# DLRM tower on eight cores: bounded gathers with offsets added by GpSimd, constants loaded in eight pieces, wider products

**Profiler page.** How to read it: one execution, slowest core, us unless ns; L and a number is a source line. 1 busy time by engine, 2 the same in 40 slices (tenths; PEclk the granted TensorE clock), 3 DMA queues, 4 the chain that set the end, 5 groups by cost and what they waited for, 6 DMA issues and landing times.

```text
span 156.1 us, 2173 instructions; the slowest of 8 cores (92.4 to 156.1 us)
## 1 busy us (share of the span) xinstructions
PE 64.3 (41%) x920; PEld 48.3 (31%) x920; DVE 33.2 (21%) x98; ACT 24.8 (16%) x72; POOL 60.8 (39%) x68
## 2 busy tenths in 40 slices
PE   0070520000200100000000006988997999798974
PEld 0050410000100000000000004765875687567762
DVE  1010000000000000000001011274457344747461
ACT  3010000001000000000001002241454233433531
POOL 2777777777777777777750000000000000000000
PEclk9999999999999999999999999999999999999999
DMA  3859963333433343333430000000000000000000
GB/s 34 207 125 231 307 169 119 101 101 113 112 112 101 101 113 114 108 101 103 112 117 4 0 0 0 4 0 4 0 4 2 0 4 2 4 0 0 4 4 0
DMA packets 3948, 10.69 MB, mean 68 GB/s; under 512 B 1377, under 2 KB 1506, under 8 KB 3810
## 3 DMA queue, kind: packets, MB, share of 16 engines
q0 software_dynamic: 3072, 8.39, 19.2%
q1 hardware_dynamic: 866, 2.16, 5.5%
HBM read 10.54 MB, written 0.00 MB: 68 GB/s over the span
## 4 chain that ended last, share of the span: by engine, by line
another core or an unknown queue 51%; PE 27%; DVE 12%; issue 7%; DMA 1%; ACT 0%; DVEq 0%
PE gp L308 10%; PE xp L289 7%; DVE rows_t L481 4%; PE mlp L328 4%; DVE square L497 3%; DVE dots L488 3%; PE mlp L358 2%; DMA places_sb<-places 1%; PE mlp L340 1%; DVE feat L509 1%; PE gp L328 1%; PE mlp L347 0%; DVE feat_t L519 0%; PE mlp L368 0%
## 5 line engine op out<-in xcount | busy, mean ns | idle before, releaser
L274 POOL DMA_INDIRECT rows<-table,row_of x64 | 60.6, 948 | 19.6 <-issue 17.0
L308 PE MATMUL gp<-rows_t 128*64 128x64 f32 x512 | 26.7, 245 | 61.2 <-DVE rows_t L481 31.0
L308 PEld LDWEIGHTS gp<-rows_t 128*64 128x64 f32 x512 | 20.8, 152 | 68.9 <-issue 33.6
L289 PE MATMUL xp<-ident,rows 128*128 128x128 f32 x128 | 24.0, 316 | 25.3 <-issue 16.5
L488 DVE COPY dots<-gp 32x128 f32<-32x128 f32 (+2 forms) x34 | 9.7, 285 | 91.0 <-remote 73.0
L289 PEld LDWEIGHTS xp<-ident,rows 128*128 128x128 f32 x128 | 15.9, 158 | 29.6 <-issue 27.6
L424 ACT COPY rows_t<-xp 128x512 f32<-128x512 f32 (+1 forms) x17 | 9.7, 573 | 67.6 <-remote 39.3
L431 ACT COPY dots<-gp 32x128 f32<-32x128 f32 (+2 forms) x34 | 8.5, 249 | 53.3 <-remote 46.0
L481 DVE COPY rows_t<-xp 128x512 f32<-128x512 f32 (+1 forms) x16 | 10.8, 675 | 16.6 <-issue 7.7
L328 PE MATMUL mlp<-w_sb,feat_t 128*64 128x256 f32 (+1 forms) x80 | 6.9, 341 | 1.6 <-DVE feat_t L519 1.6
L497 DVE STREAM_TRANSPOSE square<-dots 128x256 f32<-128x256 f32 x10 | 5.6, 603 | 0.5
(11 more groups left out here) (33 smaller groups left out, 15.3 us busy)
## 6 DMA issues: line engine op xcount, KB each, us to landing
rows<-table,row_of POOLq DMA_INDIRECT x64
w_sb<-w SPq DMA_DIRECT2D x1, 1024.0 KB
w_sb<-w SPq DMA_DIRECT2D x1, 512.0 KB
small_sb<-small SPq DMA_DIRECT2D x1, 432.0 KB, 4.4
ident<-eye SPq DMA_DIRECT2D x1, 64.0 KB, 3.4
cap_dense<-dense SPq DMA_DIRECT2D x1, 40.5 KB, 3.4
places_sb<-places SPq DMA_DIRECT2D x1, 32.5 KB, 1.8
y<-y_row SPq DMA_DIRECT2D x1, 1.0 KB
```

Source lines behind the costliest of these rows:

```text
L274: pool.indirect_dma_start(out=rows[:, g, :], out_offset=None, in_=table[:, :], in_offset=bass.IndirectOffsetOnAxis(ap=row_of[:, g:g + 1].b ...
L289: done = nc.tensor.transpose(xp[u % NXP][:, h, c, :], rows[:, first + h, c * P:(c + 1) * P], ident[:, :])
L308: done = nc.tensor.matmul(gp[r % 2][q:q + PAIR, at:at + PAIR], x, x, start=(c == 0), stop=(c == NCHUNK - 1))
```

**Starting point.**

- median of 3 runs: 158.04 us (157.85 to 158.05)
- profiled execution, span of the slowest core (core 3): 156.1 us
- same execution, fastest core (core 7): 92.4 us
- PE busy (core 3): 64.3 us, 41%
- DVE, ACT busy: 33.2 us, 24.8 us
- POOL busy: 60.8 us, 39%
- DMA: 10.69 MB, of it 8.39 MB by the gathers

**Task.**

```python
e = jnp.stack([tbl_0[ids[:, 0]], ..., tbl_31[ids[:, 31]]], axis=1)   # [2048, 32, 256], float32
dots = jnp.einsum('bnd,bmd->bnm', e, e)                              # 32 x 32 for each sample
z = dots[:, iu, ju]                                                  # the 496 pairs i < j
h = jnp.concatenate([z, dense_ctx], axis=1)                          # 496 + 16 = 512
h = jnp.maximum(h @ W_top1 + b_top1, 0.0)                            # 512 x 512
h = jnp.maximum(h @ W_top2 + b_top2, 0.0)                            # 512 x 256
y = h @ W_top3                                                       # 256 x 1
```

**Change tried.**

- GpSimd adds the table starts itself, one group's column at a time, each just ahead of that group's gather; before, VectorE did it once for all.
- From the sixth gather on, GpSimd waits until TensorE has transposed the group five back (`AHEAD = 5`). `transposed` and `gathered` now count groups, not units.
- Ids, identity matrix and dense features come in one DMA. All other constants, W1 and W2 too, are one array, loaded in 8 DMAs of 16 partitions each, behind the gathers 1, 5, 9, ... 29; TensorE waits for them ahead of the first layer 1.
- The products of the rows are 128x128 blocks, except in the last batch, where they stay 64x64.
- The first two batches (128 samples) pass the layers together, as one part; the bias of layer 1 is then added by ScalarE with the Relu. The other parts are single batches, as before.

```diff
 SIZES = (16, 16, 16, 8, 8)
+PARTS = ((0, 1), (2,), (3,), (4,))
+AHEAD = 5
+LOAD_BEHIND = (1, 5, 9, 13, 17, 21, 25, 29)
...
-BEFORE_DOTS = {"pick": 2, "score": 10}
-AFTER_DOTS = {"turn": 0, "features": 4, "layer1": 4, "flip": 6, "layer2": 8, "layer3": 12}
+BATCH_BEFORE_DOTS = {"pick": 2}
+BATCH_AFTER_DOTS = {"turn": 0, "features": 4}
...
+PART_BEFORE_DOTS = {"score": 12}
+PART_AFTER_DOTS = {"layer1a": 4, "layer1b": 6, "flip": 8, "layer2": 10, "layer3": 14}
+TILED_BEFORE_DOTS = {"score": 10}
+TILED_AFTER_DOTS = {"layer1a": 4, "layer1b": 4, "flip": 6, "layer2": 8, "layer3": 12}
...
         @block.sync
         def _(sp):
-            sp.dma_start(places_sb[:, :], places).then_inc(places_loaded, 16)
-            sp.dma_start(ident[:, :], eye).then_inc(eye_loaded, 16)
-            sp.dma_start(cap_dense[:, :], dense).then_inc(dense_loaded, 16)
-            sp.dma_start(small_sb[:, :], small).then_inc(small_loaded, 16)
-
-            sp.wait_ge(gathered[1], 16 * UNIT)
-            sp.dma_start(w1_sb[:, :, :], w1).then_inc(w1_loaded, 16)
-            sp.dma_start(w2_sb[:, :, :], w2).then_inc(w2_loaded, 16)
-            sp.wait_ge(y_ready, nbatch)
+            sp.dma_start(early_sb[:, :], early).then_inc(early_loaded, 16)
+            for i, g in enumerate(LOAD_BEHIND):
+
+                part = slice(i * P // len(LOAD_BEHIND), (i + 1) * P // len(LOAD_BEHIND))
+                sp.wait_ge(gathered[g], 16)
+                sp.dma_start(consts_sb[part, :], consts[part, :]).then_inc(consts_loaded, 16)
+            sp.wait_ge(y_ready, npart)
...
         @block.gpsimd
         def _(pool):
-            pool.wait_ge(row_of_ready, 1)
-            for u, (first, n) in enumerate(units):
-                for g in range(first, first + n):
-                    pool.indirect_dma_start(
-                        out=rows[:, g, :], out_offset=None, in_=table[:, :],
-                        in_offset=bass.IndirectOffsetOnAxis(ap=row_of[:, g:g + 1].bitcast(uint32), axis=0),
-                    ).then_inc(gathered[u], 16)
+            pool.wait_ge(early_loaded, 16)
+            for g in range(ngroup):
+                if g >= AHEAD:
+
+                    pool.wait_ge(transposed, g - AHEAD + 1)
+                nc.gpsimd.tensor_tensor(row_of[:, g:g + 1], places_sb[:, g:g + 1], places_sb[:, ngroup:],
+                                        ALU.add).then_inc(row_of_ready, 1)
+                pool.wait_ge(row_of_ready, g + 1)
+                pool.indirect_dma_start(
+                    out=rows[:, g, :], out_offset=None, in_=table[:, :],
+                    in_offset=bass.IndirectOffsetOnAxis(ap=row_of[:, g:g + 1].bitcast(uint32), axis=0),
+                ).then_inc(gathered[g], 16)
...
                 first, n = units[u]
-                pe.wait_ge(gathered[u], 16 * n)
                 if u >= NXP:
 
                     rows_t_taken(pe, u - NXP)
                 for h in range(n):
+                    pe.wait_ge(gathered[first + h], 16)
                     for c in range(NCHUNK):
                         done = nc.tensor.transpose(xp[u % NXP][:, h, c, :], rows[:, first + h, c * P:(c + 1) * P],
                                                    ident[:, :])
-                done.then_inc(transposed, 1)
+                    done.then_inc(transposed, 1)
...
                 for g in range(first, first + n):
 
+                    step = PAIR if batch_of[g] == last else P
                     for c in range(NCHUNK):
-                        for q in range(0, P, PAIR):
-                            x = rows_t[:, g % RING, c, q:q + PAIR]
+                        for q in range(0, P, step):
+                            x = rows_t[:, g % RING, c, q:q + step]
                             at = (g - start) * P + q
-                            done = nc.tensor.matmul(gp[r % 2][q:q + PAIR, at:at + PAIR], x, x,
+                            done = nc.tensor.matmul(gp[r % 2][q:q + step, at:at + step], x, x,
                                                     start=(c == 0), stop=(c == NCHUNK - 1))
...
-            dve.wait_ge(places_loaded, 16)
-            nc.vector.tensor_tensor(row_of[:, :], places_sb[:, 0:ngroup],
-                                    places_sb[:, ngroup:].broadcast_to([P, ngroup]), ALU.add).then_inc(row_of_ready, 1)
```

More of the change, by code:

```diff
@@ L72, in batches, with part_ranges @@
     return [(sum(SIZES[:b]), n) for b, n in enumerate(SIZES)]
-def small_sizes():
-    return sorted({n * NSLOT for n in SIZES})
+def part_ranges():
+    starts = [first for first, n in batches()]
+    return [(starts[p[0]], sum(SIZES[b] for b in p)) for p in PARTS]
 def plan(ngroup):
@@ L86, in plan, with stages_at @@
     ends = [first + n for first, n in batches()]
-    last = len(ends) - 1
-    def stages_at(unit, follow, follow_late):
+    part_ends = [first + n for first, n in part_ranges()]
+    last, last_part = len(ends) - 1, len(part_ends) - 1
+    def stages_at(unit, of_batch, of_late_batch, of_part, of_tiled_part):
         first, n = unit
-        return [(stage, b) for b in range(last) for stage, after in (follow if b < last - 1 else follow_late).items()
-                if first < ends[b] + after <= first + n]
+        at = [(stage, b) for b in range(last)
+              for stage, after in (of_batch if b < last - 1 else of_late_batch).items()
+              if first < ends[b] + after <= first + n]
+        at += [(stage, p) for p in range(last_part - 1)
+               for stage, after in (of_part if len(PARTS[p]) > 1 else of_tiled_part).items()
+               if first < part_ends[p] + after <= first + n]
+        return at
     stages = []
@@ L98, in plan, with dlrm_tower @@
         stages.append(("rows", u))
-        stages += stages_at(unit, BEFORE_DOTS, LATE_BEFORE_DOTS)
+        stages += stages_at(unit, BATCH_BEFORE_DOTS, LATE_BATCH_BEFORE_DOTS, PART_BEFORE_DOTS,
+                            TILED_BEFORE_DOTS)
         stages += [("dots", w) for w in (u - 1, u) if w >= 0 and (sum(units[w]) in ends) == (w == u)]
-        stages += stages_at(unit, AFTER_DOTS, LATE_AFTER_DOTS)
-    stages.append(("finish", last))
+        stages += stages_at(unit, BATCH_AFTER_DOTS, LATE_BATCH_AFTER_DOTS, PART_AFTER_DOTS,
+                            TILED_AFTER_DOTS)
+    stages.append(("finish", last_part))
     return units, rounds, stages
-def dlrm_tower(nc, places, table, dense, w1, w2, small, eye, out):
+def dlrm_tower(nc, early, table, consts, out):
     fp32 = mybir.dt.float32
@@ L111, in dlrm_tower @@
     ACT = mybir.ActivationFunctionType
-    ngroup = places.shape[1] - 1
+    ncap = 1 + len(SIZES) * NROW
+    ngroup = early.shape[1] - 1 - P - ncap
     units, rounds, stages = plan(ngroup)
@@ L117, in dlrm_tower @@
     last = nbatch - 1
-    K1, nhid1 = w1.shape[1:]
+    K1, nhid1, nhid2 = NHID
     M1 = nhid1 // P
-    nhid2 = w2.shape[2]
     NHALF = K1 // NCLASS
     assert NHALF == 2 and NROW == NDENSE
-    samples = [n * NSLOT for first, n in batch]
-    tiles = [P // s for s in samples]
+    part = part_ranges()
+    npart = len(part)
+    last_part = npart - 1
+    part_of = {b: p for p, of in enumerate(PARTS) for b in of}
+    samples = [n * NSLOT for first, n in part]
+    tiles = [P // n for n in samples]
     outs1 = [nhid1 // t for t in tiles]
     outs2 = [nhid2 // t for t in tiles]
+    assert all(n * t == P for n, t in zip(samples, tiles))
     NXP = 2
@@ L143, in sem @@
             return ctx.enter_context(nc.semaphore(name))
-        places_sb = sb("places_sb", [P, ngroup + 1], int32)
+        early_sb = sb("early_sb", [P, ngroup + 1 + P + ncap], int32)
+        places_sb = early_sb[:, 0:ngroup + 1]
+        ident = early_sb[:, ngroup + 1:ngroup + 1 + P].bitcast(fp32)
+        cap_dense = early_sb[:, ngroup + 1 + P:].bitcast(fp32)
         row_of = sb("row_of", [P, ngroup], int32)
@@ L152, in dlrm_tower @@
         feat = sb("feat", [P, nbatch, NROW * RUN])
[L154 to L162, removed]
-        y_row = sb("y_row", [1, ngroup * NSLOT])
[L165 to L173, removed]
+        consts_sb = sb("consts_sb", list(consts.shape))
+        small_sizes = sorted({n for n in samples if n < P})
+        widths = [M1, nhid2, nhid2, K1 * nhid1, M1 * nhid2]
+        for n in small_sizes:
+            widths += [nhid1 * n // P, nhid2 * n // P, nhid2 * n // P, n]
+        starts = [sum(widths[:i]) for i in range(len(widths) + 1)]
+        fields = [consts_sb[:, left:right] for left, right in zip(starts, starts[1:])]
+        bias1_t, bias2, weight3, w1_flat, w2_flat = fields[0:5]
+        small_parts = {n: fields[5 + 4 * i:9 + 4 * i] for i, n in enumerate(small_sizes)}
+        w1_sb = w1_flat.rearrange("p (k n) -> p k n", n=nhid1)
+        w2_sb = w2_flat.rearrange("p (k n) -> p k n", n=nhid2)
+        feat_t = sb("feat_t", [P, K1, ngroup * NSLOT])
+        sum1 = [sb(f"sum1_{p}", [P, outs1[p]]) for p in range(npart)]
+        hid1 = [sb(f"hid1_{p}", [P, outs1[p]]) for p in range(npart)]
```

(181 more changed lines are left out.)

29 lines of the change are left out of this document (9 added, 20 removed).

**Effect.** New time over old: 0.7408, so faster.

| | before | after |
|---|---|---|
| median of 8 runs each | 157.45 us (157.01 to 158.05) | 117.25 us (116.36 to 118.64) |
| span of the slowest core, profiled execution | 156.1 us (core 3) | 114.6 us (core 3) |
| span of the fastest core | 92.4 us | 108.4 us |
| PE busy, core 3 | 64.3 us | 74.4 us |
| POOL busy, core 3 | 60.8 us | 74.1 us |

The ratio of the times is 0.7408, 95% interval 0.7375 to 0.7441. The change is faster by 26%. The ratio compares fast runs alone, and all medians in this text are of all runs. Ahead of it the two dies were 60 us apart; now they are 3 us apart, because one came down by 41 us and the other went up by 16.

A forecast was written before the change was run, and what follows sets the result against it. The prediction took GpSimd to become the bound everywhere: fast-core spans of 92.4 to 97.5 us, plus 19 for adds and 1 for waits, gave a span of 112 to 117. It said 112 us, as adds might cost less; range 98 to 132.

The forecast's parts named there:

- The cause: TensorE on the slow cores: a window of five gathers ends its crawl, bringing them close to the fast ones, minus about 60 us.
- The starving of instructions: TensorE on core 3: unbroken gather traffic keeps its own instructions away, single products with 2.65 us idle between, then 30.23 us of nothing.
- Weights in pieces: Weight loads: in pieces they land under the gathers, worth nothing.
- The price of the adds: GpSimd ahead of each gather: an add and a semaphore, taken as 0.3 us, 64 times, 19 us.
- the 1 us that was forecast for them: GpSimd's waits at the window of five: 7.5 us covers the 3.44 us landing, so it binds only in layers, 1 us.
- GpSimd as the bound everywhere: All cores: with an add and a semaphore ahead of each gather, GpSimd becomes what sets the time.
- Short stalls: The slow die: perhaps keeps some short stalls; no us were added for them.
- Wider products that relieve a TensorE that isn't the bound: TensorE: wider products and shared layers relieve it, but it is not the bound then; no us counted.
- The sum: Whole kernel: 92.4 to 97.5, plus 19, plus 1, gives 112 to 117 us of span; time about 2 us over it.

**Why the prediction was right, and where its steps were not.**

The forecast was 112 us, range 98 to 132; the kernel took 117.25 us. Direction and size held. Its steps:

**The cause.** The prediction held that unbroken gather traffic starves TensorE of its instructions on one die, and that letting go only five gathers at a time cures it. That the bound is the cure is shown: the kernel before with the bound alone took 123.7 us, which is 33.9 of the 40.2 us gained, and the kernel after with the bound opened took 147.8 us, 30.5 us more. The main cause of the gain is therefore the bound.

What it cures is only in part what the prediction said. Traffic as such is refuted: with plain loads from SyncE, unbounded and at 213 to 335 GB/s where the gathers brought about 105, no die lagged and the kernel took 84.9 us. Those loads also took rows that lie one behind the other, so whether it is GpSimd's issuing or the scattered rows stays open; it is the stream of gathers.

The starving of instructions is refuted for the longest idle stretch. The prediction read TensorE's 30.23 us of idle on the slowest core before as nothing at all. They were a wait for a copy by VectorE. VectorE had stood still until 84.75 us for products that TensorE's records show done at 18.75 us, 66 us earlier; on the fastest core the same hand-over took 0.05 us. TensorE had started later instructions up to 62.89 us in the meantime, so it wasn't stuck in those products; the word of them came late. With the bound opened in the kernel after, the wait from TensorE's transposes to their copy grew from 3.1 to 11.0 us while gathers went on, and the way back, from copy to TensorE, took 0.05 us. So what is late on the lagging die is the hand-over from TensorE to the other engines. What spaced TensorE's single instructions 2.9 us apart is still open.

A delay that grows while the gathers run, and that in the kernel before outlasts them by some 10 us (core 2: last gather at 82.0 us, the copies start at 93.0), looks like something that piles up faster than it drains on one die. With the bound, GpSimd itself waits for the late hand-over, which would keep such a pile small. The pile itself is in no view of the trace; what it is, and why one die only, is open.

The Trainium skill, page "DMA: Bandwidth & Descriptors", section "SWDGE vs HWDGE vs iDMA", says that DMAs issued by GpSimd have their descriptors written by its cores into rings in SBUF, while those issued by SyncE never touch that path. The two outcomes agree with such a split (157 us and a lagging die against 84.9 us and none), but no run here shows the rings.

**Weights in pieces.** Forecast as worth nothing. For the time of the kernel that held: 157.5 us with the pieces alone, 157.6 us without. The die that doesn't lag came about 8 us later by it, which the time didn't see.

**The price of the adds.** The prediction took 0.3 us a gather, 19 us in all. The interval went from 1.21 to 1.45 us, so 0.24 us and about 15 us. The add itself runs 0.20 us; the gap ahead of the gather stayed 0.27 us. The term was 4 us too large, for the cores that pay it. On the fastest core of each kernel the last gather moved from 79.7 to 96.4 us: about these 15 us, and 1.5 us of waits for TensorE, near the 1 us that was forecast for them.

**GpSimd as the bound everywhere.** This step failed. It holds on the die that doesn't lag. The lagging die sets the time, and there the closed loop (gather, landing, transposes, TensorE's hand-over, next gather) goes no faster when GpSimd does. With one add on VectorE in place of the 64, an undisturbed core's last gather came at 86.1 us, but the slowest core's at 102.8 us, and the kernel took 118.3 us. GpSimd stood at the bound for 23.6 us there, against 5.4 us on the slowest core with the adds. So the adds cost the time next to nothing. The two kernels ran on different chips, and a few us between them can be the chip's.

**Short stalls, put at nothing in the 112 us.** The slowest core starts its last gather 4.8 us later than core 5 of the other die (101.2 against 96.4 us), and its tail is 13.4 us against 12.0, with a granted clock of 0.50 (1.2 GHz) between 101 and 107 us where core 5 had 1.00. These 6 us are the distance between 108.4 and 114.6 us.

**Wider products that relieve a TensorE that isn't the bound.** This step failed too. With 64x64 blocks the kernel took 120.3 us, 3 us more, so the width has some worth. But it did not relieve TensorE in busy time: on the slowest cores the products alone went from 26.7 us before to 38.5 us after and all of TensorE's work from 64.3 to 74.4 us, more than the lower granted clock (1.00 before, 0.92 after) can account for. The bound alone left 123.7 us; all the rest of the change together brings 6.5 us of it, the wide products about 3 of these, unless the chip does: that variant ran on another chip, and on the die that doesn't lag it was no slower (109.4 against 109.7 us). The other 3.5 us, among the shared layers, the single early load and the rest, were not taken apart.

**The sum.** The prediction's own terms give 112 to 117 us of span, and with the 2 us that the time lies above the span 114 to 119 us, with the measured 117.25 in the middle. It then said 112 us, since the add might cost less; the adds were indeed 4 us cheaper, but with them at 15 us the terms still give 110 to 115 us, and what is above that is the lag. That the forecast came near is in part luck. Two errors pulled against each other: 19 us for adds that the time hardly sees, and nothing for what was left of the lag, 14 us between the dies when the adds are away (114.5 against 100.2 us).

**What to carry to other kernels.**

When cores with the same program end 60 us apart, read a fast and a slow core beside each other before costing any instruction: the difference was worth more than all terms of the sum. Sixty-four gathers issued by GpSimd without a wait cost one die 60 us, and a wait on the consumer five groups back won more than half of it for a price of about 7 us on the other die (101.3 us, against about 94 us for the kernel before on the same chip). Once such a loop is closed, work put on the issuing engine inside it can be nearly free, and making that engine faster can bring nothing. And a long wait is worth following back through the other engines: the copy that TensorE missed for 30 us stood behind products that had been handed over 66 us late.

**What the runs showed of the hardware that was not expected.**

- With 64 unbounded gathers by GpSimd, TensorE's hand-over to ScalarE and VectorE took 3.1, 7.4, 8.2 and 11.0 us in turn on a core of one die, and the one back 0.05 us. In the kernel before, the first hand-over of dots took 66 us on core 3 and 0.05 us on core 7 of the other die.
- The delay can outlive the gathers: in the kernel before, core 2, nothing is in flight and nothing works between 85 and 92.5 us, after the last gather and ahead of the computation. In the kernel after with its bound opened the delay didn't last so: on core 7 the next copy started at 95.26 us, 0.5 us after the start of the last gather.

```profile
85.00:92.50 7.50, 0.00 (x0) 0.00 (x0) 0.00 (x0) 0.00 (x0) 0.00 (x0) 1.00 0.00 0
```

  (stretch and its length, busy us of PE, PEld, DVE, ACT and POOL, granted clock, DMA share, GB/s.)
- Only one die of a chip shows a lag of tens of us, which one differs by the chip, and it is there in every run of the kernel before.
- A gather occupies GpSimd for 0.95 us and the last one of core 7 of the kernel before landed 3.44 us after its start. The Trainium skill, page "Perfetto Trace Analysis", section "DMA Instruction — SWDGE (GPSIMD)", says that the profiler's end of such an instruction is the writing of the last descriptor, not the moving of the data. The trace agrees.
